# Convolutions four units apart, pool and projection a unit sooner, and the gate projected at the start of B0, in a pipelined state-space, attention and expert kernel

### What does this kernel compute?

```python
def ssm(x):                      # 256 inner channels, 16 states, 4 taps
    xn = layernorm(x) * ln_g + ln_b
    xi, z = split(xn @ in_w.T)
    xs = silu(depthwise_causal_conv(xi, conv_w) + conv_b)
    xp = xs @ xproj_w.T          # 1 delta, 16 B, 16 C
    delta = softplus(xp[..., :1] * dt_w[:, 0] + dt_b)
    dA = exp(delta[..., None] * -exp(A_log))
    h = dA * h + delta * B * xs  # over the tokens, for each of 16 states
    y = (h * C).sum(states) + xs * D
    return (y * silu(z)) @ out_w.T + x
x = x + ssm(layernorm(x))
x = x + experts(layernorm(x))    # 8 experts, top 2, 128 -> 256, gelu, -> 128
x = x + token_statistics_attention(layernorm(x))   # 16 heads of 8, softmax over heads
x = x + experts(layernorm(x))
```

### Which lines change?

The four convolutions of the next sequence move from units B1.5, B1.7, B2.4, B2.7 to B1.6, B2.2, B2.6, B3.2, and the copies of the second and fourth out of `prep_bank` from pair 0 to pair 3 of B2 and B3. The output projection's first half goes from B0.6 to B0.5, the logits of the attention's pool from A0.7 to A0.6. The four gate projections of B0 move from units 3 to 6 to units 0 to 3. ScalarE copies each into `zs` between its gelus, and after them runs one silu in place over both halves, where four silus read the bank before.

```diff
@@ -192,6 +192,7 @@
         prep_full = sem("prep_full")
         prep_free = sem("prep_free")
         conv_ready = sem("conv_ready")
+        z_ready = sem("z_ready")
         bc_hi = sem("bc_hi")
         bc_rest = sem("bc_rest")
         bc_mid = sem("bc_mid")
@@ -509,11 +510,17 @@
                 act.wait_ge(prep_free, 1 + PREP_USES * (b - 1) + P_RAW)
                 nc.scalar.activation(ypost[q][:, :, :], ypost[q][:, :, :], ACT.Silu).then_inc(conv_ready, 1)
 
-            def z_silu(b, q, k):
+            def keep_z(b, q, k):
+
                 dh, th = k // TH, k % TH
                 act.wait_ge(prep_full, PREP_USES * (b - 1) + P_Z + k + 1)
                 nc.scalar.activation(zs[q][:, dh, th * BANK:(th + 1) * BANK], prep_bank[:, :],
-                                     ACT.Silu).then_inc(prep_free, 1)
+                                     ACT.Copy).then_inc(prep_free, 1)
+
+            def z_silu(b, q):
+
+                act.wait_ge(prep_free, 1 + PREP_USES * b)
+                nc.scalar.activation(zs[q][:, :, :], zs[q][:, :, :], ACT.Silu).then_inc(z_ready, 1)
 
             def prep_high(b, q, th):
 
@@ -715,13 +722,15 @@
             def among(q, i, slot, mslot, pair):
 
                 h, m, p = has(i, 1), has(i, 2), has(i, -1)
+                if slot == "B0" and i > 0 and has(i, 0):
+                    keep_z(i, q, pair)
                 if slot == "B0" and i > 0 and has(i, 0) and pair < DH:
                     prep_end(i, q, pair)
                 if slot == ("A3" if p else "A2") and has(i, 0):
                     scale_x(i, q, pair)
                 if slot == "B1" and p and pair < TH:
                     prep_turned(i + 1, pair)
-                if slot in ("B2", "B3") and p and pair == 0:
+                if slot in ("B2", "B3") and p and pair == 3:
                     keep_conv(i + 1, 1 - q, 1 if slot == "B2" else 3)
                 if slot == "B2" and h and pair % 2 == 0:
                     norm_turned(i, LN_FFN1, pair // 2)
@@ -759,20 +768,9 @@
                     if slot == "B3" and p:
                         silu_set()
                         conv_silu(i + 1, 1 - q)
-                    silus = (0, 1, 2, 3) if slot == "B0" and has(i, 0) and i > 0 else ()
-                    early = 2
-                    if silus:
+                    if slot == "B0" and has(i, 0) and i > 0:
                         silu_set()
-                        for k in silus[:early]:
-                            z_silu(i, q, k)
-                        if mslot == "A2" and m:
-                            norm_turned(i, LN_FFN2, 0)
-                    if silus and experts:
-                        weigh_expert(i, f, g, 0)
-                    for k in silus[early:]:
-                        z_silu(i, q, k)
-                    if silus and mslot == "A2" and m:
-                        norm_turned(i, LN_FFN2, 1)
+                        z_silu(i, q)
                     if exps:
                         exp_ln_set()
                     if (i, slot) == (0, "B0"):
@@ -785,7 +783,7 @@
                         route(i, 0)
                     if mslot == "B3" and m:
                         norm_rsqrt(i, LN_ATT)
-                    if not silus and experts:
+                    if experts:
                         weigh_expert(i, f, g, 0)
                     if slot == "A1" and p:
                         prep_soft(i + 1, 1 - q)
@@ -796,14 +794,14 @@
                         if n >= NS and p:
                             decay(i + 1, 1 - q, n - NS)
                         if n % 2 == 0:
-                            if not silus and mslot == "A2" and m:
+                            if mslot == "A2" and m:
                                 norm_turned(i, LN_FFN2, 0)
                             if experts:
                                 weigh_expert(i, f, g, 1)
                                 weigh_expert(i, f, g, 2)
                             if slot in ("B1", "B2") and p:
                                 keep_conv(i + 1, 1 - q, 0 if slot == "B1" else 2)
-                            if not silus and mslot == "A2" and m:
+                            if mslot == "A2" and m:
                                 norm_turned(i, LN_FFN2, 1)
                             if slot in ("A1", "A2") and p:
                                 prep_high(i + 1, 1 - q, 0 if slot == "A1" else 1)
@@ -1418,8 +1416,8 @@
                 q1 = 1 - q
                 at = (slot, unit)
                 if h:
-                    if at in (("B0", 6), ("B0", 7)):
-                        project(i, q1, unit - 6)
+                    if at in (("B0", 5), ("B0", 7)):
+                        project(i, q1, unit // 7)
                     if slot == "B2" and unit in (0, 2):
                         turn_normed(i, LN_FFN1, unit // 2)
                     if at == ("B2", 5):
@@ -1429,7 +1427,7 @@
                         turn_normed(i, LN_ATT, unit // 2)
                     if mslot == "A0" and unit in (1, 3):
                         qkv(i, unit // 2)
-                    if (mslot, unit) == ("A0", 7):
+                    if (mslot, unit) == ("A0", 6):
                         head_logits(i)
                     if mslot == "A1" and unit in (1, 2):
                         turn_pi(i, unit - 1)
@@ -1439,14 +1437,14 @@
                         turn_normed(i, LN_FFN2, unit // 2 - 2)
                     if (mslot, unit) == ("A2", 7):
                         logits(i, 1)
-                if has(i, 0) and i > 0 and slot == "B0" and 3 <= unit < 7:
-                    prep_z(i, unit - 3)
+                if has(i, 0) and i > 0 and slot == "B0" and unit < 4:
+                    prep_z(i, unit)
                 if p:
                     if slot == "B1" and unit < TH:
                         prep_turn(i + 1, unit)
 
-                    if at in (("B1", 5), ("B1", 7), ("B2", 4), ("B2", 7)):
-                        prep_conv(i + 1, (0 if slot == "B1" else 2) + unit // 7)
+                    if at in CONVS:
+                        prep_conv(i + 1, CONVS.index(at))
                     if slot == "B0" and i == 0 and 3 <= unit < 7:
                         head_z(unit - 3)
                     if at in (("B3", 7), ("A0", 4)):
@@ -1456,6 +1454,7 @@
 
 
             AHEAD = 1
+            CONVS = [("B1", 6), ("B2", 2), ("B2", 6), ("B3", 2)]
 
             def step(q, i):
                 if i == 1:
```

### What does the profiler show before the change?

How to read it: one execution, slowest core, us unless ns; L and a number is a source line. 1 busy time by engine, 2 the same in 40 slices (tenths; PEclk the granted TensorE clock), 3 DMA queues, 4 the chain that set the end, 5 groups by cost and what they waited for, 6 DMA issues and landing times.

```text
span 1842.0 us, 21268 instructions
## 1 busy us (share of the span) xinstructions
PE 1500.5 (81%) x7346; PEld 968.7 (53%) x7346; DVE 1525.9 (83%) x2216; ACT 1282.6 (70%) x2327; POOL 350.5 (19%) x420
## 2 busy tenths in 40 slices
PE   6363356966688999789988998799988887999998
PEld 3120023533355666456655565566655665777776
DVE  3999999899999989998999989998999999413220
ACT  3454445863678778777977787777877785676865
POOL 0001101220122212222222222212222222211222
PEclk9675578977798999899998999899999998999999
DMA  3257645984488668976798669876797787543444
GB/s 94 57 114 145 140 103 109 190 170 91 96 161 159 119 129 171 175 135 126 151 181 155 129 121 184 161 133 126 149 190 139 140 160 136 106 79 59 69 81 80
DMA packets 86698, 240.06 MB, mean 130 GB/s; under 512 B 7565, under 2 KB 34240, under 8 KB 67520
## 3 DMA queue, kind: packets, MB, share of 16 engines
q0 software_dynamic: 58320, 223.37, 63.8%
q1 hardware_dynamic: 28272, 15.34, 2.9%
HBM read 11.14 MB, written 4.19 MB: 8 GB/s over the span
## 4 chain that ended last, share of the span: by engine, by line
PE 43%; DVE 37%; issue 10%; DMA 5%; ACT 4%; POOL 0%; POOLq 0%; DVEq 0%; ACTq 0%
DVE hs L926 13%; PE ffn_bank L1347 12%; PE ffn_bank L1359 10%; DVE hs L938 7%; DVE hs L916 7%; PE prep_bank L1269 5%; PE bc_bank L1359 4%; DMA ypost<-hs 4%; PE bc_bank L1307 3%; PE bc_bank L1347 2%; DVE fn L968 1%; ACT wout_tmp L616 1%; PE side_bank L1334 1%; PE prep_bank L1277 1%; DVE du L904 1%
## 5 line engine op out<-in xcount | busy, mean ns | idle before, releaser
L926 DVE TENSOR_TENSOR_SCAN hs<-dA,hs 128x1024 f32<-128x1024 f32 x256 | 571.7, 2274 | 0.2
L1347 PE MATMUL ffn_bank<-fnT,w1s 128*128 128x512 f32 x928 | 481.2, 638 | 67.6 <-ACT hid L624 52.1
L1359 PEld LDWEIGHTS ffn_bank<-w2s,hid 128*128 128x128 f32 x3328 | 411.9, 195 | 32.9 <-issue 22.6
L1359 PE MATMUL ffn_bank<-w2s,hid 128*128 128x128 f32 x3328 | 412.4, 278 | 0.0
L1307 PE MATMUL bc_bank<-bcs,sel 96*128 96x512 bf16 x512 | 215.4, 428 | 219.2 <-DVE hs L916 183.4
L624 ACT ACTIVATE hid<-ffn_bank 128x512 f32<-128x512 f32 x464 | 267.4, 599 | 101.7 <-PE ffn_bank L1347 98.9
L1347 PEld LDWEIGHTS ffn_bank<-fnT,w1s 128*128 128x128 f32 x928 | 182.2, 203 | 265.9 <-issue 150.1
L938 DVE TENSOR_TENSOR hs<-hs,bc_bank 128x1024 f32<-128x1024 f32 x256 | 301.3, 1213 | 23.6 <-PE bc_bank L1307 22.8
L451 POOL DMA_DIRECT2D ypost<-hs x128 | 109.5, 855 | 1108.2 <-DVE hs L938 1091.3
L616 ACT ACTIVATE wout_tmp<-ffn_bank,wt 128x128 f32<-128x128 f32 x832 | 236.2, 379 | 119.0 <-PE ffn_bank L1359 118.8
L462 POOL DMA_DIRECT2D xres<-wout_tmp x256 | 240.9, 1062 | 371.4 <-ACT wout_tmp L616 331.9
(11 more groups left out here) (187 smaller groups left out, 1377.8 us busy)
## 6 DMA issues: line engine op xcount, KB each, us to landing
ypost<-hs POOLq DMA_DIRECT2D x128, 1024.0 KB, 7.1
xres<-wout_tmp POOLq DMA_DIRECT2D x256, 256.0 KB, 7.7
delta<-aux POOLq DMA_DIRECT2D x14, 1024.0 KB, 13.3
delta<-soft POOLq DMA_DIRECT2D x7, 1024.0 KB, 13.3
piX<-in_x SPq DMA_DIRECT2D x8, 512.0 KB, 4.3
xres<-in_x SPq DMA_DIRECT2D x8, 512.0 KB, 10.7
out<-xres SPq DMA_DIRECT2D x8, 512.0 KB, 7.3
w1s<-in_w SPq DMA_DIRECT2D x1, 1024.0 KB, 6.4
```

The costliest lines, as they stand in the source:

```text
L926: last = nc.vector.tensor_tensor_scan(h[:, dh, :], dA[j % 3][:, dh, :], h[:, dh, :], 0.0, ALU.mult, ALU.add)
L1347: nc.tensor.matmul(ffn_bank[bank][:, :], w1s[:, e, fc * P:(fc + 1) * P], fnT[f][:, th * BANK:(th + 1) * BANK], start=True, stop=True).then ...
L1359: last = nc.tensor.matmul(ffn_bank[bank][:, tb * C:(tb + 1) * C], hid[:, v, fc, tb * P:(tb + 1) * P], w2s[:, e, fc, :], start=(fc == 0), s ...
```

### How long did it take before?

| what | value |
|---|---|
| device time, median of 3 | 1844.05 us |
| the profiled execution | 1843.87 us, its span 1842.0 us |
| TensorE (PE) busy | 1500.5 us, 81% |
| VectorE (DVE) busy | 1525.9 us, 83% |
| ScalarE (ACT) busy | 1282.6 us, 70% |
| GpSimd (POOL) busy | 350.5 us, 19% |
| scans, L926 | x256, 571.7 us, 2274 ns each |
| multiplications by C, L938 | x256, 301.3 us, 1213 ns each, idle before them 23.6 us |
| multiplications by B, L916 | x256, 299.2 us, 1209 ns each, idle before them 9.6 us |
| spreads, L1307 | x512, 215.4 us, 428 ns each |
| convolutions, L1269 | x224, 113.9 us |
| chain that ended last | PE 43%, DVE 37%, issue 10%, DMA 5%, ACT 4% |

### What was predicted before the run?

VectorE was taken as the bound, with only its waits for TensorE to gain: net 6.5 us a round over four rounds plus 1 us made 27 us at most, cut to 24, so 1844 - 24 = 1820 us, range 1806 to 1837.

### Did it help?

The kernel needs nearly the same time, 0.23% less.

| | before | after |
|---|---|---|
| device time, median of 20 runs each | 1844.35 us (1841.62 to 1846.99) | 1839.86 us (1836.58 to 1844.66) |
| ratio, 95% interval | | 0.9977 (0.9970 to 0.9984) |
| the profiled execution, its span | 1843.87 us, 1842.0 us | 1839.15 us, 1837.3 us |
| VectorE, TensorE, ScalarE busy | 1525.9, 1500.5, 1282.6 us | 1529.5, 1502.2, 1293.1 us |

Faster by 4.5 us or 0.23%, where 24 us were forecast. In the profiled pair 2.5 of the 4.7 us of span lie ahead of the first scan (it starts at 63.7 us before, at 61.2 us after).

What follows compares the result with a forecast made beforehand.

Steps and rivals of the forecast that it cites:

- VectorE sets the pace: Between 800 and 1000 us VectorE is busy 187.44 of 200 us, so time can only come from its waits.
- 4.5 to 5 of the 6.5 us a round: Waits for spreads in the multiplications by C and B, 6.6 us a round, should shrink by this much.
- Four units apart, TensorE can catch up between them: Convolutions spaced over B1 to B3 let TensorE recover, removing some 4.5 to 5 of 6.6 us a round.
- 3 of 27 us: Taken off the 27 us maximum because TensorE, at 89%, is ready less often against a faster VectorE.
- B1.6 was right: The convolution in unit 6 of B1 was forecast to end in time; no size given for it alone.
- may leave a wait of 1 us: Unit 2 of B2, where the convolution shares its unit with a transposition: a possible 1 us wait.
- half of one: Unit 6 of B2: its convolution may leave a wait of half of 1 us.
- The sum: Gains from convolutions, head logits and projection less 1 us of new waiting in B0: net 6.5 us a round.
- I estimate 1 us of new waiting a round: B0: three gate projections of 0.595 us each move ahead of the spread its first multiplication by C needs.
- should lose nearly all of their 3.0 us: Head logits and projection, a unit (over 2 us) sooner, lose nearly all their 3.0 us of waits a round.
- ScalarE has slack for its 2 us more: ScalarE, busy 156.97 of 200 us between 800 and 1000 us, can take 2 us more work.
- The strongest way to a slower result: Gate projections in B0 units 0 to 3 and B2.2 delay spreads: some 11 us a round added, 1850 us; slower 0.07.

### Why was the prediction wrong?

The prediction said that VectorE sets the pace, that its waits for TensorE of 9.6 us a round are all there is to gain, that 6.5 us of them would go in each of four full rounds, and that the kernel would take 1820 us. It took 1839.86 us, against 1844.35 before. In the profiled pair the four full rounds take 802.2 us where they took 802.6. (Below, B2.2 is unit 2 of slot B2; a half of a slot is the stretch of one of its two states on VectorE, and the kernel has two scans and four multiplications in each.)

**The main cause.** The moved convolutions, which were to bring 4.5 to 5 of the 6.5 us a round, gave back what they gained. A convolution is 3.6 to 3.7 us of TensorE between two spreads, wherever it stands, and four units of distance do not make it shorter. With the convolutions moved and nothing else the kernel took 1841.41 us (ratio 0.9988, 0.9978 to 0.9998): in a full round VectorE gained 1.9 us in B1 and 3.3 us in B2's second half and lost 1.9 us in B2's first half, 2.3 us in A0's first half, 0.8 us in A0's second half and 0.2 us in B3's second half. With the projection and the pool's logits moved and nothing else it took 1838.48 us, ratio 0.9972 (0.9954 to 0.9991). So these two small moves bring 5.8 us, the convolutions 2.8 us, and the gate, moved alone, costs 6.0 us (1850.23 against 1844.25, ratio 1.0040, 1.0025 to 1.0055). The three sum to 2.6 us faster where the whole was 4.5 us faster, which is within the intervals. How much of their 2.8 us the convolutions brought is open: in the trace the four full rounds take 804.3 us against 802.6, the other rounds 1.9 us less, and 2.4 us of the difference lie ahead of the first scan, where nothing changed.

Point by point:

- **VectorE sets the pace, all its waits end with TensorE: right for the kernel before.** A half without a wait stayed at its length (8.89 us for the plain one) in all eight kernels. After, 1.0 of 33.7 us of waits in the full rounds end with ScalarE. The 9.6 us a round were read between 400 and 1300 us, which is not the four full rounds (590.8 to 1393.4 us); over these it is 9.4 us. But time does not follow the waits one to one: they fell by 4.3 us over the four rounds and the rounds by 0.4, as there are 44 waits in the place of 21 and each costs 0.1 us more than its length (10.77 against 8.89 us for a half with 1.79 us of wait).
- **"Four units apart, TensorE can catch up between them": the step that failed.** It was tested by where each convolution ends, and not by where VectorE stands when it ends. For a faster VectorE it took off 3 of 27 us. B1.6 was right: the wait there went, 10.77 to 8.89 us, but for one round of the four (9.81). B2.2 "may leave a wait of 1 us": it left 1.9 us with the convolutions alone and 1.8 to 3.6 us in the whole change. B2.6 "half of one": it left 1.55 us (0.84 and 0.71). Both halves of one multiplication wait, since the spread after the late one is a unit of experts behind it. So of B1's and B2's gain of 6.6 us, for which 4.5 to 5 were put down, 0.7 to 3.4 us came.
- **The sum had no term for A0, and that was 2.3 us a round.** A half that has no wait in the trace of before was taken to stay so. But the fourth convolution in B3.2 held back B3's last gelus by 3.92 us and with them the copy, table load, silu, weights and decays that ScalarE must do before A0's first gelu. That gelu starts 2.8 us ahead of VectorE's first scan of A0 before, and 1.0 us behind it after. With that convolution cut to one tap of four it starts 1.3 to 1.4 us ahead, A0's first half was 9.61 us again, and the kernel took 1832.87 us (ratio 0.9935, 0.9913 to 0.9957). With the convolution whole and 1.49 us taken out of ScalarE's silu, it starts 0.2 us ahead and the half shrank by 1.27 us, so the delay goes through ScalarE.
- **"I estimate 1 us of new waiting a round" for the gate: right in size and place for the whole change, but by luck, and three times too low for the gate alone.** It counted three gate projections of 0.595 us. That is one record, and a projection leaves two (56 records for four projections in each of seven rounds): it takes 1.02 us, so 3.1 us for three and not 1.8. Of these B0's first half lost 0.6 us in three full rounds, and 2.2 in the one in which TensorE's clock is low there, which happens to be 1.0 us a round. With everything but the gate's part the four full rounds take 797.8 us and with it 802.2, so 1.1 us a round, and the time is 1835.32 us (ratio 0.9957, 0.9944 to 0.9971) where the whole change has a ratio of 0.9977 (0.9970 to 0.9984). With the gate alone they take 816.0 us, against 802.6: beside B0 two places the estimate did not have grew by 1.3 to 1.8 us a round each, the second halves of B1 and of A1. In B1 TensorE waited for ScalarE before, 2.4 us in three waits; with the gate's part moved it runs to the limit of the spreads, idles 3.35 us, and gets half the clock just ahead of a convolution. In A1 a stretch at the lower clock falls on the output projection of the attention, for which VectorE then waits 1.3 to 1.5 us. That the clock makes the difference in B1 is shown in part: in the whole change the one full round that keeps the full clock in B1, behind the same idle time, has 10.71 us in B2's first half, the others 12.0 to 12.5.
- **A1's second half had no term either, and what it loses comes with a lower clock.** In the 32 full rounds of the eight traces it took 18.0 to 18.6 us in the 16 in which a stretch at the lower clock began 4.8 to 6.5 us after its start, and 17.0 us in the 16 without. Two of the four rounds of the whole change, all four of the gate alone and none of before are among the 16. It comes and goes between rounds of one kernel, so 1.0 to 1.5 us of a single round's difference can be of this kind.
- **Projection and head logits "should lose nearly all of their 3.0 us": 2.1 us a round came in the whole change** (17.14 to 15.82 and 13.17 to 12.37 us), and 3.0 us with these two moved alone (17.14 to 15.8 and 13.17 to 11.52). In the whole change the logits have a wait of 0.5 us left and the multiplication behind them one of 0.2 us. These two moves alone gave 2.4 to 2.9 us in three full rounds and lost 1.3 us in the fourth. The gate's move alone also takes away the projection's wait, so beside it the earlier projection gains nothing more in B0.
- **"ScalarE has slack for its 2 us more": not tested by itself.** ScalarE is busy 70% in both traces, yet with the convolution of B3.2 in front of it the chain at the end of B3 has none: the 1.49 us taken out of it came back as 1.27 us. The share of the whole span said nothing on it.
- **The strongest way to a slower result** named the gate projections in B0 and the convolution in B2.2 as the places, and they were two of those that lost time. Its size, 11 us a round, was far off.

One gate projection of after, in round 4, with its two records:

```profile
790.16 1.02 PE L1275 MATMUL prep_bank<-xnT,zw 128*128 128x512 f32 x2
```

Not settled: of the 4.5 us, the profiled pair shows 0.4 in the full rounds, 1.3 in the first three and 1.9 in the last one with scans, part of which the final slots without scans take back; single executions differ by 5 to 8 us, so one pair can't divide 4.5. The experiments show the parts by their medians.

On the clock, the Trainium skill's page "TensorE: Matmul & The Clock Gate" (Part 1, What's actually happening) says that the array gets 1.2 GHz when it has been idle and 2.4 GHz when it has been busy. The traces agree: in 15 of 16 full rounds with the gate moved the granted clock fell in the last 1.3 us of TensorE's idle 3.35 us in B1 or within 0.2 us behind it, and in round 3 of three of these kernels 16 records of 128 columns took 3.49 to 3.62 us there and 1.95 at the higher level. In one of the 16 the clock stayed up behind the same idle time.

### What carries over to other kernels?

When two engines are both about 90% busy side by side, as here, a wait in the trace can be the place where the slack ran out and not where the work is too much: moving the long operation then moves the wait. For each place it may go, compare when it ends with when the bottleneck engine will be there after it has gained its time, and do that for the slots behind as well, through every engine whose last work was delayed. Small operations that end just too late for one wait (the projection, the logits) were the better first move here. And a change in several parts should be timed in parts: here one of three cost what another brought.

### What did the runs show of the hardware that was not expected?

A stretch at TensorE's lower clock can be free or dear by where it falls. B0's first units, in rounds 3 to 7 of eight traces: with the gate in its old place a low stretch fell there in 11 of 20 rounds, and B0's first half was 11.16 us with and without it. With the gate projected in those units it was 13.4 to 13.5 us in the 8 rounds with such a stretch and 11.8 us in the 12 without. Windows of B0 in after, round 4 and round 5:

```profile
785.00:789.00 4.00, 3.58 (x10) 1.76 (x11) 4.00 (x5) 3.97 (x8) 0.00 (x0) 1.00 0.61 103
...
984.00:988.00 4.00, 3.57 (x6) 1.67 (x7) 4.00 (x5) 3.12 (x7) 0.00 (x0) 0.57 0.59 101
```

and, in round 5, TensorE's first experts of B0 at the lower clock, the same four records at the higher, and the two waits that follow:

```profile
984.83 3.32 PE L1345 MATMUL ffn_bank<-fnT,w1s 128*128 128x512 f32 x4
...
989.07 1.88 PE L1345 MATMUL ffn_bank<-fnT,w1s 128*128 128x512 f32 x4
...
994.94 1.22 DVE L936 TENSOR_TENSOR hs<-hs,bc_bank 128x1024 f32<-128x1024 f32 x1 [0.54 <-PE bc_bank L1305]
...
997.66 1.22 DVE L936 TENSOR_TENSOR hs<-hs,bc_bank 128x1024 f32<-128x1024 f32 x1 [1.51 <-PE bc_bank L1305]
```

In B1 the low stretch came in 15 of 16 full rounds of the four kernels with the gate moved and in none of the 16 of the four with the gate in its old place. Three of the four have the convolutions moved as well, and of their twelve full rounds the one without it, round 4 of after, has the shortest first half of B2, 10.71 us against 12.0 to 12.5.
